# A transformer block on eight cores: one chain over 256 queries, or two over 128 each

## The chip, the cores and the metric

The kernel runs on the 8 NeuronCores of one Trainium2 chip. Each core has TensorE (PE: matmuls and transposes into PSUM), VectorE (DVE), ScalarE (ACT), GpSimd (POOL) and SyncE (SP), which only issues DMAs here. The engines run side by side, each takes its own instructions strictly in program order, and they wait for each other by semaphores. The time is device time of the slowest core, in microseconds (us). The cores exchange nothing.

## The reference

Two layers act on x (2 batches, 1024 tokens, 256 channels) with a context of 154 tokens, 16 heads of 16 channels.

```python
# layer 0
h = _ln(x, ln1_g, ln1_b)
q, k, v = h @ sa_wq + sa_bq, h @ sa_wk + sa_bk, h @ sa_wv + sa_bv   # q scaled, q and k rotated
x = x + _attn(q, k, v, causal=True) @ sa_wo + sa_bo
h = _ln(x, ln2_g, ln2_b)                                            # k, v from the context y
x = x + _attn(h @ ca_wq + ca_bq, y @ ca_wk + ca_bk, y @ ca_wv + ca_bv, causal=False) @ ca_wo + ca_bo
h = _ln(x, ln3_g, ln3_b)
x = x + gelu_tanh(h @ fc1_w + fc1_b) @ fc2_w + fc2_b
# layer 1, causal over the 154 context keys, no rotation
a = softmax(mask(Q K.T / 4)) V + x ; a = _layer_norm(a)
out = gelu(a @ W1.T + b1) @ W2.T + b2 + a
```

The MLPs are 1024 wide. Everything is float32.

## The kernel before

**Tiling.** Four cores share a batch. Core j owns the tokens 4n + j, so 256 queries in two tiles of 128 (tile 0 the earlier tokens), and computes keys and values of all 1024 tokens of its batch itself. Keys come in two halves of 512.

**Scores in bf16 parts.** Queries and keys are split into three bf16 parts each (`first` and `half` steps: cast, subtract, cast, subtract), and SP copies the parts into six interleaved rows per channel of the tensors `KA`, `KC` and `Q` (`place` steps, six DMAs each, L393), so that one matmul with 96 rows gives a float32-like product. Two more rows, 96 and 97, hold minus the row maximum of each query against rows of ones in the keys.

**Attention.** For each group of four heads: `max` steps (TensorE scores query-major L559/L563, VectorE reduces them, L792 with the causal mask, L794 without, L811 in the cross attentions), a `row` step (transposes the maxima, VectorE writes two bf16 rows L819/L820, SP copies them into `Q`), then `exp` steps (TensorE scores key-major L602 and masks L610, ScalarE takes the exponential), `pv` (values L638, four heads side by side in four column groups of the array), `evac` and `turn`, which transposes and divides.

**Order.** `order()` writes one list of steps, and each engine walks it and emits its part: causal attention `sa`, output projection `wo`, norm `ln2`, cross attention `ca`, `wo`, `ln3`, MLP 0 (`up`, `down`), transposes of x (`x3`), last attention `la`, `ln4`, MLP 1. All steps of a stage work on both query tiles at once, with 256 moving columns. PSUM banks circle in two rings, `work` (4) and `exp` (3).

**Matmuls of ones.** `keep_warm` (L443) puts matmuls of ones, 256 columns each, ahead of transposes and of maxima: 12, 10 or 30 at transposes (`WARM_TR`), 70 and 48 ahead of the first maximum of the two cross attentions, 2 at each of their maxima, and 38 in all at the first twelve causal maxima. 18 of 512 columns run at the start (L453).

The norms take a root on ScalarE (L884), a reciprocal and one correction step on VectorE (L766 to L777). Weights are loaded from ScalarE's queue.

## Time and profile before

| | |
|---|---|
| median of 2 runs | 218.91 us (217.17 and 220.64) |
| profiled execution, its time and its span | 218.8 us, 217.0 us |
| spans of the eight cores | 212.9 to 217.0 us |
| busy: PE, DVE, ACT, POOL | 177.0, 116.6, 77.6, 25.8 us |
| matmuls of ones behind the start | 274, 37.3 us busy |
| mean granted clock of TensorE, by core | 0.953 to 0.976 |

The rows come from one execution, on the core that took longest. Times in a timeline are counted from the span's start. In float32 one matmul of the program stands as two in the trace. A granted clock of 1.00 is 2.4 GHz, of 0.50 it is 1.2 GHz; values between are means over a window that holds both.

### The profile page before, as it was taken

The page shows a single profiled execution, that of the slowest core. Times are in us where ns is not written, and L with a number is a line of the kernel's source. Part 1 is how long each engine was busy: PE and PEld are TensorE (multiplying, and loading weights), DVE is VectorE, ACT ScalarE, POOL GpSimd, SP SyncE. Part 2 cuts the span into 40 slices and gives each one's busy share as a digit, 9 for nine tenths or more (in the row PEclk, how much of TensorE's full clock was granted, in tenths as well). Part 3 has the DMA queues.
Part 4 walks back from the last instruction along what each step waited for, and adds up shares of the span by engine and source line. Part 5 has one row for each costly group of instructions (what it writes and reads, how often), then busy time and mean ns, then how long its engine had stood idle before and what let it go on. Part 6 is the DMA issues. An engine that isn't in the chain of part 4 may idle for free.

```text
span 217.0 us, 3688 instructions; the slowest of 8 cores (212.9 to 217.0 us)
## 1 busy us (share of the span) xinstructions
PE 177.0 (82%) x1392; PEld 116.4 (54%) x1392; DVE 116.6 (54%) x300; ACT 77.6 (36%) x161; POOL 25.8 (12%) x29
## 2 busy tenths in 40 slices
PE   3767985886899989998697688798988697985993
PEld 1233554541345446467486533577867585454882
DVE  1976999989958996402392942070014187143001
ACT  2065023300234655781700066454341003755320
POOL 8910364000040000000000000001100000005000
PEclk9978999997559999999999999999999969999999
DMA  5970186740074210492005000005830500000001
GB/s 125 269 255 4 52 236 148 185 108 1 0 176 147 63 40 4 108 337 84 3 0 145 1 5 0 3 0 159 239 128 6 145 1 5 1 3 0 0 0 48
DMA packets 12281, 17.56 MB, mean 81 GB/s; under 512 B 1740, under 2 KB 7656, under 8 KB 12136
## 3 DMA queue, kind: packets, MB, share of 16 engines
q1 hardware_dynamic: 9416, 10.35, 17.7%
q10 hardware_dynamic: 2848, 6.97, 10.8%
q8 instruction: 11, 0.18, 0.3%
q14 instruction: 6, 0.05, 0.1%
HBM read 10.51 MB, written 0.26 MB: 50 GB/s over the span
## 4 chain that ended last, share of the span: by engine, by line
PE 49%; DVE 26%; issue 9%; DMA 6%; SPq 4%; ACT 3%; ACTq 1%; DVEq 0%
PE ps_o L638 9%; PE ps_work L653 7%; PE ps_exp L665 6%; PE ps_exp L602 6%; DVE swap L726 5%; SPq L393 3%; PE ps_work L559 3%; PE ps_work L494 3%; PE ps_work L443 3%; DVE mcol L811 3%; DMA KA<-part 2%; PE ps_work L645 2%; DVE rot L730 2%; DVE ps_work L792 2%; PE ps_work L474 2%
## 5 line engine op out<-in xcount | busy, mean ns | idle before, releaser
L941 ACT ACTIVATE probs<-ps_exp 128x512 f32<-128x512 f32 (+4 forms) x72 | 34.2, 501 | 72.2 <-PE ps_exp L610 49.0
L443 PE MATMUL ps_work<-ones 128*128 128x256 bf16 x274 | 37.3, 276 | 0.9 <-DVE mcol L792 0.8
L443 PEld LDWEIGHTS ps_work<-ones 128*128 128x128 bf16 x274 | 26.2, 99 | 6.6 <-DVE mcol L792 2.4
L792 DVE CUSTOM_DVE_ANT_0 ps_work<-ps_work,mask_wide 128x512 f32<-128x512 f32 x32 | 21.7, 708 | 3.3 <-PE ps_work L559 3.1
L559 PE MATMUL ps_work<-KA,Q_sa 96*128 96x512 bf16 x48 | 21.2, 450 | 1.2 <-DMA KA<-part 1.0
L811 DVE TENSOR_REDUCE mcol<-ps_work 128x2 f32<-128x308 f32 (+2 forms) x32 | 13.2, 464 | 9.6 <-PE ps_work L566 5.5
L844 DVE TENSOR_TENSOR x<-x,ps_exp 128x512 f32<-128x512 f32 x2 | 1.4, 689 | 31.6 <-PE ps_exp L665 31.6
L653 PE MATMUL ps_work<-hT_ln,w_up 128*128 128x256 f32 x64 | 16.2, 381 | 2.4 <-issue 2.4
L602 PE MATMUL ps_exp<-Q_sa,KA 98*128 98x256 bf16 (+7 forms) x128 | 17.2, 242 | 0.0
L665 PE MATMUL ps_exp<-w_down,hid 128*128 128x256 f32 x64 | 16.1, 379 | 0.0
L828 DVE RECIPROCAL rec<-ps_work 128x8 f32<-128x8 f32 x12 | 2.4, 204 | 23.6 <-PE ps_work L645 23.6
L638 PE MATMUL ps_o<-probs,V 128*17 128x256 f32 (+7 forms) x256 | 14.7, 305 | 0.3 <-ACT probs L941 0.3
L653 PEld LDWEIGHTS ps_work<-hT_ln,w_up 128*128 128x128 f32 x64 | 12.0, 190 | 4.4 <-issue 2.8
L955 ACT ACTIVATE hid<-ps_work,col 128x256 f32<-128x256 f32 x16 | 7.6, 473 | 18.4 <-PE ps_work L653 18.4
L1005 POOL TENSOR_TENSOR rot<-rot,part 128x1024 f32<-128x1024 f32 (+1 forms) x2 | 2.9, 1460 | 93.7 <-DVE part L738 93.7
L602 PEld LDWEIGHTS ps_exp<-Q_sa,KA 98*128 98x128 bf16 x128 | 10.0, 102 | 7.2 <-issue 4.6
L665 PEld LDWEIGHTS ps_exp<-w_down,hid 128*128 128x128 f32 x64 | 12.1, 190 | 1.9
L880 ACT ACT_TABLE_LOAD x9 | 11.5, 1283 | 0.9 <-PEq L1092 0.7
L610 PE MATMUL ps_exp<-mask,idb 128*128 128x64 bf16 (+1 forms) x56 | 11.7, 210 | 0.0
L726 DVE SCALAR_TENSOR_TENSOR swap<-ps_work,col,sinT 64x512 f32<-64x512 f32 (+2 forms) x20 | 11.4, 570 | 0.3
L794 DVE TENSOR_REDUCE mcol<-ps_work 128x1 f32<-128x512 f32 x16 | 10.2, 682 | 1.5 <-PE ps_work L559 1.3
L559 PEld LDWEIGHTS ps_work<-KA,Q_sa 96*128 96x128 bf16 x48 | 5.0, 104 | 10.0 <-issue 4.3
(130 smaller groups left out, 260.5 us busy)
## 6 DMA issues: line engine op xcount, KB each, us to landing
KA<-part SPq DMA_DIRECT2D x12, 256.0 KB, 3.9
Q_sa<-part SPq DMA_DIRECT2D x12, 128.0 KB, 2.7
w_up<-in_fc ACTq DMA_DIRECT2D x2, 512.0 KB, 7.6
w_down<-in_fc ACTq DMA_DIRECT2D x2, 512.0 KB, 10.1
w_down<-in_l1w ACTq DMA_DIRECT2D x2, 512.0 KB, 6.9
w_up<-in_l1w ACTq DMA_DIRECT2D x1, 1024.0 KB, 6.9
KC<-part SPq DMA_DIRECT2D x12, 80.0 KB, 7.3
Q_ca<-part SPq DMA_DIRECT2D x6, 128.0 KB, 2.4
```

What stands on the lines that cost most here:

```text
L443: pe.matmul(dst[:, 0:HALF], ones3[:, :], ones3[:, :].unsqueeze(1).to_broadcast([P, HALF // P, P]), start=True, stop=True)
L559: mm = pe.matmul(dst[:, :], q, head_of(KA[:, :, half], hh)[0:SROW, :], start=True, stop=True)
L602: mm = pe.matmul(dst[:, i * w:(i + 1) * w], kk, q, start=(i == 0), stop=(att == "ca"), skip_group_check=True)
L610: mm = pe.matmul(d, idb[:, :], m.unsqueeze(1).to_broadcast([P, nh, hi - lo]), start=False, stop=True, skip_group_check=True)
L638: mm = pe.matmul(ps_o[p0:p0 + HD + 1, n % 2, q0:LQ], v, pr, start=first, stop=last, skip_group_check=True)
L653: mm = pe.matmul(dst[:, 0:LQ], w_up[l][:, t, m * P:(m + 1) * P], hT[("ln3", "ln4")[l]][:, t, :], start=(t == 0), stop=(t == KT - 1))
L665: mm = pe.matmul(dst[:, t * E:(t + 1) * E], hid[:, nth["up", l, m] % 2, t * P:(t + 1) * P], w_down[l][:, m, :], start=False, stop=(m == NM ...
L726: ins = dve.scalar_tensor_tensor(shaped(swap[lo:lo + 64, f, 0:w]), shaped(src[hi:hi + 64, 0:w]), c0(bias, f, hi, hi + 64), angle(sinT, hi, ...
L792: ins = dve.tensor_tensor_reduce(src[:, :], src[:, :], mask_wide[:, :], 1.0, NEG, ALU.add, ALU.max, dst)
L811: ins = dve.tensor_reduce(mcol[:, n % NSLOT, 0, h:h + m, t], view[:, i:i + m, :], AX.X, ALU.max)
L880: act.activation(scratch[0:1, nth[s]:nth[s] + 1], eps[0:1, :], s[1])
L941: act.activation(dst, src, ACT.Exp, scale=SCALE).then_inc(free(s), 1)
```

## The change

The two query tiles become two chains of steps, `chain(0)` and `chain(1)`, each from the causal weighted sums to the store. Every step on queries now takes one tile, with 128 moving columns, except MLP 1, whose `up` and `down` steps stay common (`JOINT`). The maxima of each tile are separate threads. A table, `PLAN`, merges nine threads into one list: a word such as `b3` takes the next three steps of thread b.

- Tile 0 needs only the first half of the keys: its causal scores take key blocks 0 to 3, those of tile 1 all eight. Scores of 16 heads of a tile share one PSUM bank of sums, read once per attention.
- All matmuls of ones but the first 18 are gone.
- Biases of queries, context keys and both MLPs' hidden layers become matmuls of three bf16 rows with ones (`add_column_bias`, L541 in the order below); they were added on VectorE or in ScalarE's activation.
- The norms' inverse root is one power on POOL, followed by the same correction; ScalarE loads no table for roots. Sum and first subtraction of the rotated second keys and of tile 1's causal queries move to POOL and ScalarE (`POOL_SUM`), all splitting of keys too (`SPREAD`).
- The rows of ones of `KA` and `KC` come by DMA from a new input instead of fills on POOL.
- All loads are issued by SP, in the same list as the copies of parts and maxima.
- The ring `work` has 3 banks, and the `up` steps use the ring `exp`. The second half of x's keys is loaded behind the first rotation tables.

```diff
-WARM_TR = {"oT_sa": 12, "oT_ca": 12, "ln2": 10, "ln3": 10, "ln4": 30}
-WARM_WAIT = {"sa": {**dict.fromkeys(range(12), 2), 0: 8, 8: 10}, "ca": {0: 70}, "la": {0: 48}}
-WARM_MAX = {"sa": 0, "ca": 2, "la": 2}
-SA_LAG, CROSS_LAG = 22, 10
...
-LATE = (("k", 1), ("ctxk", 0), ("ca", 0), ("la", 0))
+RINGS = {"work": 3, "exp": 3}
+RING_OF = {"max": "work", "up": "exp", "exp": "exp", "row": "work", "turn": "work", "warm": "work", "tr": "work",
+           "proj": "work", "v": "work", "wo": "work", "ctxv": "work"}
+SPREAD = (("k", 0), ("k", 1), ("sa", 1), ("ctxk", 0), ("ctxk", 1))
+POOL_SUM = (("k", 1), ("sa", 1), ("ctxk", 0))
+JOINT = (False, True)
...
+        return [([h], half) for half in range(t + 1) for h in range(HG)]
+    return [([0, 1, 2], 0), ([3, 4, 5], 0), ([6, 7], 0)]
...
+        first = KBT * t
+        return [(hg, kbs) for hg in range(NHG)
+                for kbs in [(kb,) for kb in range(first + 2)] + [(first + 2, first + 3)]]
+    return [(hg, ("A",)) for hg in range(NHG)] + [(None, ("B",))]
...
+def maxima(att, t):
+    out = []
+    for g in range(groups(att)):
+        for u in range(len(max_units(att, t))):
+            out.append(("max", att, t, g, u))
+            if g and u == 0:
+                out.append(("row", att, t, g - 1))
+    return out + [("row", att, t, groups(att) - 1)]
...
+def weighted(att, t):
+    n = len(exp_units(att, t))
+    out = []
+    for u in range(n + PV_LAG):
+        if u < n:
+            out.append(("exp", att, t, u))
+        if u >= PV_LAG:
+            out.append(("pv", att, t, u - PV_LAG))
+    return out + [("evac", att, t), ("turn", att, t)]
+
...
+def mlp(l, t):
+    n = ups(t)
+    out = [("up", l, t, 0), ("up", l, t, 1)]
+    for j in range(n):
+        out += [("down", l, t, j)] + [("up", l, t, j + 2)] * (j + 2 < n)
     return out
...
+def chain(t):
+    return (weighted("sa", t) + [("tr", "oT_sa", t), ("wo", "sa", t), ("stats", "ln2", t), ("tr", "ln2", t)]
+            + project(("ca", t)) + weighted("ca", t)
+            + [("tr", "oT_ca", t), ("wo", "ca", t), ("stats", "ln3", t), ("tr", "ln3", t)] + layer(0, t)
+            + [("tr", "x3", t)] + project(("la", t)) + weighted("la", t)
+            + [("addatt", t), ("stats", "ln4", t), ("tr", "ln4", t), ("lnout", t)] + layer(1, t) + [("store", t)])
...
+def threads():
+    return {
+        "s": [("stats", "ln1", 0), ("warm", WARM_START), ("tr", "ln1", 0), ("tr", "ln1", 1)]
+             + project(("k", 0), [("proj", ("sa", 0), 0), ("first", ("sa", 0), 0)]) + [("place", ("sa", 0))]
+             + [("v", 0), ("v", 1)],
+        "r": [("stats", "ln1", 1), ("tr", "ln1", 2), ("tr", "ln1", 3)] + project(("sa", 1)) + project(("k", 1))
+             + [("v", 2), ("v", 3)],
+        "c": [("load", n) for n in ("context", "ca_wk", "ca_wv", "l1_wk", "l1_wv")] + project(("ctxk", 0)) + [("ctxv", 0)]
+             + project(("ctxk", 1)) + [("ctxv", 1), ("load", ("up1", 0)), ("load", ("up1", 1))],
+        "l": [("load", n) for n in ("x", "sa_wo", "ca_wq", "lnrow", "ca_wo", ("up0", 0), ("up0", 1), ("down0", 0), ("down0", 1),
+                                    "l1_wq", ("down1", 0), ("down1", 1))],
+        "m": maxima("sa", 0) + maxima("ca", 0) + maxima("la", 0),
+        "n": maxima("sa", 1) + maxima("ca", 1) + maxima("la", 1),
+        "u": [s for l in range(2) if JOINT[l] for s in mlp(l, None)],
+        "a": chain(0),
+        "b": chain(1),
+    }
+
+
+PLAN = """
+s4 r1 s3 r2 s4 c1 s1 r1 s2 r6 s2 r1 l1 r1 c1 m4 l1 c1 m8 r1 m2 r1 a1 c1 a1 n1 c1 a2 m2 n1 a2 m2 a1 c1 m1 r1 n1 m1 a1
+n1 a1 n1 a1 n1 c1 a1 n1 a2 n1 a3 n1 a1 n1 a1 n1 a1 n1 a1 c1 n1 a2 n2 a1 l2 n1 a1 n1 a1 b3 a1 b2 n1 b1 n1 l1 b1 a1 n1
...
+    for word in PLAN.split():
+        steps = left[word[0]]
+        out += steps[:int(word[1:])]
+        del steps[:int(word[1:])]
...
-            def keep_warm(dst, n):
-
-                once(s_ones3, 1)
-                for _ in range(n):
-                    pe.matmul(dst[:, 0:HALF], ones3[:, :], ones3[:, :].unsqueeze(1).to_broadcast([P, HALF // P, P]), start=True, stop=True)
...
-                    keep_warm(dst, WARM_TR.get(what, 0))
...
+                        add_column_bias(d, bias_row(bias)[:, f * P:(f + 1) * P], w, start=(f == 0))
...
-                    keep_warm(dst, (hg == 0 and WARM_WAIT[att].get(u, 0)) or WARM_MAX[att])
...
+            sp.dma_start(KA[SROW:SROW + 2].rearrange("r h c f n -> r (h c f n)").bitcast(F32), ones).then_inc(s_kones, 16)
+            sp.dma_start(KC[SROW:SROW + 2].rearrange("r l h f n -> r (l h f n)").bitcast(F32),
+                         ones[:, 0:HH * KT * LYP]).then_inc(s_kones, 16)
...
+                    if unit not in POOL_SUM:
                         after_read(dve, s)
                         link(dve.tensor_tensor(r, r, v, ALU.add))
...
-            pool.memset(KA[SROW:SROW + 2].rearrange("r h c f n -> r (h c f n)").bitcast(I32), TWO_ONES).then_inc(s_kones, 1)
...
+                elif k == "stats":
+
+                    z, nt = norms[s[1:]], tiles_of[s[1:]]
+                    pool.wait_ge(s_half, 1)
+                    pool.wait_ge(s_mv, z + 1)
+                    pool.tensor_tensor(root[:, z, 0:nt], base[:, z, 0:nt], minus_half[:, 0:1].to_broadcast([P, nt]), ALU.pow).then_inc(s_root, 1)
+                    pool.wait_ge(s_root, z + 1)
...
+                    if unit in POOL_SUM:
+                        after_read(pool, ("proj", unit, f))
+                        pool.tensor_tensor(r, r, piece(swap_of(unit), unit, f), ALU.add).then_inc(s_sumd[unit], 1)
+                        pool.wait_ge(s_sumd[unit], f + 1)
```

**TensorE, first causal maxima.** Before, matmuls of ones (L443) stand between the products of queries and keys (L559):

```order
L559 MATMUL ps_work<-KA,Q_sa 128x512
L443 MATMUL ps_work<-ones 128x256 x2
L559 MATMUL ps_work<-KA,Q_sa 128x512
L443 MATMUL ps_work<-ones 128x256 x2
L559 MATMUL ps_work<-KA,Q_sa 128x512
L443 MATMUL ps_work<-ones 128x256 x10
L559 MATMUL ps_work<-KA,Q_sa 128x512
L443 MATMUL ps_work<-ones 128x256 x2
L559 MATMUL ps_work<-KA,Q_sa 128x512
L443 MATMUL ps_work<-ones 128x256 x2
L559 MATMUL ps_work<-KA,Q_sa 128x512
L443 MATMUL ps_work<-ones 128x256 x2
```

In the changed kernel the products (L668) stand alone, with the maxima's transposes (L687), until tile 0's first exponentials (L724, mask L729):

```order
L668 MATMUL ps_work<-KA,Q_sa 128x512 x5
L687 MATMUL ps_work<-idf,mcol 4x128
L668 MATMUL ps_work<-KA,Q_sa 128x512 x4
L687 MATMUL ps_work<-idf,mcol 4x128
L668 MATMUL ps_work<-KA,Q_sa 128x512 x3
L724 MATMUL ps_exp<-Q_sa,KA 128x128 x4
L729 MATMUL ps_exp<-mask,idb 128x4x32
L724 MATMUL ps_exp<-Q_sa,KA 128x96 x4
L729 MATMUL ps_exp<-mask,idb 128x4x32
L668 MATMUL ps_work<-KA,Q_sa 128x512
L724 MATMUL ps_exp<-Q_sa,KA 128x64 x4
L729 MATMUL ps_exp<-mask,idb 128x4x32
```

The fillers are gone, and tile 0's exponentials begin behind twelve maxima.

**VectorE, ahead of the first maximum.** Before, all four steps of the second keys' split (L738 to L746) stand ahead of it (ISA L792):

```order
L730 TENSOR_TENSOR rot<-rot,swap 128x512
L724 SCALAR_TENSOR_TENSOR rot<-ps_work,col,cosT 128x512
L726 SCALAR_TENSOR_TENSOR swap<-ps_work,col,sinT 64x512 x2
L730 TENSOR_TENSOR rot<-rot,swap 128x512
L738 CAST part<-rot 128x1024
L742 TENSOR_TENSOR rot<-rot,part 128x1024
L744 CAST part<-rot 128x1024
L746 TENSOR_TENSOR part<-rot,part 128x1024
L792 ISA ps_work,mcol<-ps_work,mask_wide 128x512
L792 ISA mcol 128x1
```

In the change only the rotation's three products of each piece (L835, L837) are left there, behind those of tile 1's queries (L879, L881):

```order
L903 TENSOR_TENSOR parts<-rots,parts 128x256
L879 TENSOR_TENSOR rots<-ps_work,cosT 128x256
L881 TENSOR_TENSOR swaps<-ps_work,sinT 64x256 x2
L835 SCALAR_TENSOR_TENSOR rot<-ps_work,col,cosT 128x512
L837 SCALAR_TENSOR_TENSOR hid<-ps_work,col,sinT 64x512 x2
L835 SCALAR_TENSOR_TENSOR rot<-ps_work,col,cosT 128x512
L837 SCALAR_TENSOR_TENSOR hid<-ps_work,col,sinT 64x512 x2
L947 ISA ps_work,mcol<-ps_work,mask_wide 128x512
L947 ISA mcol 128x1
```

Sum and split have moved to POOL and ScalarE.

**TensorE, behind the causal attention.** Before, from the last turn over output projection (L516) and norm to the cross queries' projection (L494); L538 and L542 are context values:

```order
L443 MATMUL ps_work<-ones 128x256 x12
L474 MATMUL ps_work<-idf,a_sa 128x128 x4
L437 MATMUL ps_work<-bias,ones 128x512
L516 MATMUL ps_work<-w_sa_wo,hT_oT_sa 128x256 x4
L437 MATMUL ps_work<-bias,ones 128x256
L538 MATMUL ps_work<-w_up,cT 128x256 x2
L437 MATMUL ps_work<-bias,ones 128x256
L542 MATMUL ps_work<-w_up,cT 128x256 x2
L443 MATMUL ps_work<-ones 128x256 x10
L474 MATMUL ps_work<-idf,xn_ln 128x128 x4
L494 MATMUL ps_work<-hT_ln,w_ca_wq 128x256 x4
L443 MATMUL ps_work<-ones 128x256 x70
```

In the change, the two chains cross there: tile 1's output projection (w_sa_wo), turn and output projection of tile 0 (w_ca_wo), then the norms' transposes (L575) and tile 1's cross queries:

```order
L746 MATMUL ps_o<-probs,VB 17x128 x16
L536 MATMUL ps_work<-bias,ones 128x256
L637 MATMUL ps_work<-w_sa_wo,hT_oT 128x256 x2
L767 MATMUL ps_work<-idf,osb 128x128 x4
L575 MATMUL ps_work<-idf,a 128x128 x2
L536 MATMUL ps_work<-bias,ones 128x256
L637 MATMUL ps_work<-w_ca_wo,hT_oT 128x256 x2
L575 MATMUL ps_work<-idf,xn 128x128 x2
L541 MATMUL ps_work<-ones,bias 128x128
L614 MATMUL ps_work<-hT_ln,w_ca_wq 128x128 x2
L541 MATMUL ps_work<-ones,bias 128x128
L614 MATMUL ps_work<-hT_ln,w_ca_wq 128x128 x2
```

Instead of 92 matmuls of ones, tile 0's steps of one attention further on stand between those of tile 1.

## Rows read from the trace of the kernel before

**Rows 1.** The page, its parts 1 and 2: busy us of engines; granted clock.
```profile
PE 177.0 (82%) x1392; PEld 116.4 (54%) x1392; DVE 116.6 (54%) x300; ACT 77.6 (36%) x161; POOL 25.8 (12%) x29
...
PEclk9978999997559999999999999999999969999999
```

**Rows 2.** Instructions by line and form: count, busy us, mean ns, idle before.
```profile
L443 PE MATMUL ps_work<-ones 128*128 128x256 bf16 x274 | 37.3, 276 | 0.9 <-DVE mcol L792 0.8
```

**Rows 3.** Windows by stage: us, busy (instructions) PE, PEld, DVE, ACT, POOL; clock, DMA.
```profile
41.50:95.90 54.40, 48.13 (x519) 24.20 (x518) 40.75 (x111) 22.75 (x51) 2.90 (x4) 0.87 0.35 95
95.90:118.30 22.40, 17.60 (x130) 14.62 (x131) 9.73 (x26) 6.28 (x14) 0.00 (x0) 1.00 0.28 86
118.30:136.30 18.00, 14.62 (x160) 7.76 (x160) 9.73 (x30) 7.10 (x16) 0.00 (x0) 1.00 0.01 2
136.30:147.40 11.10, 8.85 (x59) 7.51 (x60) 4.75 (x17) 6.11 (x14) 0.79 (x1) 1.00 0.01 1
147.40:161.70 14.30, 14.27 (x65) 12.11 (x65) 0.00 (x0) 5.36 (x10) 0.79 (x1) 1.00 0.68 200
161.70:173.00 11.30, 7.85 (x61) 6.57 (x62) 3.90 (x7) 0.87 (x3) 0.00 (x0) 1.00 0.26 73
173.00:192.90 19.90, 17.82 (x189) 11.10 (x190) 10.08 (x30) 7.74 (x17) 0.00 (x0) 0.91 0.01 2
192.90:199.40 6.50, 4.31 (x37) 3.50 (x37) 3.75 (x14) 4.18 (x7) 1.66 (x3) 1.00 0.01 3
199.40:213.70 14.30, 14.25 (x65) 12.08 (x65) 0.01 (x1) 3.79 (x8) 1.15 (x2) 1.00 0.00 0
```

**Rows 4.** Timeline of VectorE, first keys and first maxima: start, duration.
```profile
17.86 0.75 DVE L724 SCALAR_TENSOR_TENSOR rot<-ps_work,col,cosT 128x512 f32<-128x512 f32 x1 [2.61 <-PE ps_work L494]
...
42.17 0.73 DVE L792 CUSTOM_DVE_ANT_0 ps_work<-ps_work,mask_wide 128x512 f32<-128x512 f32 x1
...
42.82 0.73 DVE L792 CUSTOM_DVE_ANT_0 ps_work<-ps_work,mask_wide 128x512 f32<-128x512 f32 x1
...
44.11 2.48 DVE L794 TENSOR_REDUCE mcol<-ps_work 128x1 f32<-128x512 f32 x4
...
51.30 0.28 DVE L820 SCALAR_TENSOR_TENSOR mrow<-ps_work,mrow 8x128 bf16<-8x128 f32 x1
```

**Rows 5.** Timeline around the placement of the cross queries, SP and PE.
```profile
112.80 3.70 SPq L393 DMA_DIRECT2D Q_ca<-part  x6
...
118.29 0.37 PE L563 MATMUL ps_work<-KC,Q_ca 96*128 96x154 bf16 x3 [1.49 <-DMA Q_ca<-part]
```

**Rows 6.** Timelines of POOL and of VectorE in the first microseconds.
```profile
2.18 6.92 POOL L974 MEMSET KA<- 2x8192 int32 x1
...
6.94 2.19 DVE L766 TENSOR_SCALAR nw<-mv 128x4 f32<-128x4 f32 x1
```

**Rows 7.** Timeline of TensorE in the causal attention, groups of four heads.
```profile
82.25 0.63 PE L638 MATMUL ps_o<-probs,V 128*17 128x256 f32 x8
82.81 0.34 PE L602 MATMUL ps_exp<-Q_sa,KA 98*128 98x192 bf16 x2
...
85.97 0.40 PE L602 MATMUL ps_exp<-Q_sa,KA 98*128 98x128 bf16 x4
86.20 0.22 PE L610 MATMUL ps_exp<-mask,idb 128*128 128x128 bf16 x1
...
87.26 0.41 PE L638 MATMUL ps_o<-probs,V 128*17 128x128 f32 x8
87.61 0.27 PE L602 MATMUL ps_exp<-Q_sa,KA 98*128 98x32 bf16 x4
```

**Rows 8.** Windows around the two falls of the granted clock.
```profile
51.50:57.50 6.00, 5.81 (x16) 1.79 (x15) 6.00 (x16) 0.73 (x2) 0.00 (x0) 0.51 0.01 1
...
60.00:65.20 5.20, 5.20 (x34) 2.09 (x33) 2.92 (x7) 1.70 (x5) 2.63 (x2) 0.50 0.77 191
...
175.00:178.00 3.00, 3.00 (x21) 2.34 (x19) 2.51 (x7) 0.00 (x0) 0.00 (x0) 0.52 0.00 0
```

More of the change, by code:

```diff
@@ new lines, in weighted, with project @@
+def weighted(att, t):
[7 more added lines that the diff above has]
+    return out + [("evac", att, t), ("turn", att, t)]
+PV_LAG = 2
+def project(unit, middle=()):
+    out = []
+    for f in range(pieces(unit)):
+        out += [("proj", unit, f), ("first", unit, f)]
+    out += list(middle)
+    if unit in SPREAD:
+        out += [("half", unit, f) for f in range(pieces(unit))]
+    return out + [("place", unit)]
@@ L197, in order, with build @@
     return out
[L200 removed]
+def build(nc, xk, xq, ctxT, sq, fcw, cols, rows, lnrow, ident, maskw, masks, trig, ones, out):
     ORDER = order()
```

1082 lines of the change are left out of this document (552 added, 530 removed).

## The prediction

> **What bounds the kernel now.** I read the page first. TensorE is busy for 82% of 217.0 us and nearly always at the full clock [rows 1], but 37.3 us of that are matmuls of ones [rows 2], so its real load is far smaller and waiting can be won back. The stage table shows where the time lies [rows 3]: projections of the keys to 41.5 us, causal attention to 95.9, and from there a single chain of eight stages. In the causal stage VectorE takes the maxima: one masked maximum starts every 0.65 us (42.17, 42.82), four plain ones take 2.48, so 0.62 each [rows 4]. 32 of the one and 16 of the other are 30.7 us of the stage's 40.75 us of VectorE. After 95.9 no engine bounds. Each stage waits for the one ahead: 22.4 us pass until the first cross-attention product, with only 9.73 us of VectorE; the six copies of one query tensor alone take 3.70 us to issue (112.80 to 116.50), and the matmul behind them starts at 118.29 [rows 3, 5]. Only the two MLP stages, 14.3 us each, are full of real matmuls [rows 3].
>
> **Up to the first maximum.** Before, it starts at 41.5 because VectorE first splits the second half of the keys into three parts; now POOL and ScalarE do that, and the first maximum needs only the first half and tile 0. The 6.92 us fill of the key tensor on POOL goes, under which VectorE's small steps stood still to 9.13 [rows 6]: about 1.8 us back, 0.5 of it spent again on the inverse root, now on POOL. Its price no row shows: from nothing (it takes the place of a root on ScalarE and a reciprocal) to some 2 us, the longest small step here (2.19). I take 0.5, nearer to the undisturbed ones, for each of four on the path. First keys on VectorE from about 16.5, two pieces at 3.3 us (three passes of 0.75 [rows 4], a sum of 0.7, a cast of 0.35), the two query tiles 3.3 and 1.5, second keys 4.5 without sum and split, and 2 us for collisions with POOL: 34.4. The copies of tile 0's queries land at about the same time, behind six key copies. I take 35: 6.5 us earlier.
>
> **Causal attention.** The number of maxima stays 48: 20.6 + 9.9 us. Eight pairs of row steps at 0.57 (two of the 0.28 us of [rows 4]) are 4.6, against four before; combining 0.8. To these VectorE now adds what tile 0 does further on: turn 0.7, context keys 2.4, and for the normalization and cross queries some 5.8 of the two-tile 9.73 us [rows 3]. Sum 44.8; from 35 on, with 2 more for in-order waits, VectorE ends at 82. TensorE's real work in that stretch is 38 us, hidden while the clock is full. The groups split in two cost little: four score matmuls of 128 columns take 0.23 us (85.97 to 86.20) and four value matmuls of 128 columns 0.35 (87.26 to 87.61) [rows 7], against 0.56 for 256 columns (82.25 to 82.81), so the 16 additional value groups add 2.3 us of TensorE, covered by VectorE here. Behind the last maximum two groups of heads of tile 1 and tile 0's cross products stand on TensorE, 10 us. The fillers of this stage go too. Before, two fillers stood at only the first twelve maxima; once they ended the clock fell at 51.5 and stayed at half to 65.2, for 5 us even while TensorE ran without a gap [rows 8]. Now the first 12 maxima stand alone again, so I expect the fall again, and price it at 3 us: during maxima alone half the clock is hidden (a maximum's matmul takes 0.43 of 0.65 us), during the first 5 to 6 us of mixed work it isn't. Tile 1's attention is then over at 82 + 3 + 10 = 95, practically where the common one ended. The gain is not here: it is that tile 0 is one attention ahead.
>
> **Behind it.** The end is set by tile 1 and, at the last MLP, by both. Per stage, from the widths of [rows 3]:
> - 22.4 to 21.3: passes over one tile save about 4.2 (VectorE 9.73 to some 6.5, and two of four products of 0.43, as 32 of them and a bias fill 14.3 us of the MLP), but six issues and their landing stay, and tile 0's table load, turn, add and normalization stand ahead on ScalarE and VectorE: 3.1 back.
> - 18.0 to 12.8: half of 9.73 us of maxima, then row copies (3), then half the weighted sum with tile 0's down matmuls in between (5).
> - 11.1 to 7.8: 22 fillers (22 x 0.11 = 2.4) and half the projection go.
> - 14.3 to 8.0: half of the MLP, plus eight bias matmuls of 0.11.
> - 11.3 to 9.8: half of projection and splits; the placement stays.
> - 19.9 to 12.5, as the cross-attention.
> - 6.5 to 6.0, then 14.3 to 15.2 (common, with 8 bias matmuls), then 3.3.
>
> Sum 96.7 against 121.1. Where 274 fillers lay no time is won by itself: the long rows of 70 and 48 hid under placements. TensorE would carry 65 us of real work in these 96.7: both MLPs 27.4 and 2.2 of bias, 32 value groups at 0.35, 11.2; scores 6.3; projections 5.8; maxima and masks 4.4; transposes 5.1; rest 2.6.
>
> The Trainium skill's page "TensorE: Matmul & The Clock Gate", section "Back-to-back issue gap", gives 81 ns for each 128-column matmul in a stream with weight loads, against the 57 ns that 0.23 us for four makes here [rows 7]; by it, the 160 score matmuls of 128 columns would cost 4 us more, and the sum would be some 205. The trace's row decides.
>
> **The clock behind it.** This is the largest unknown. With fillers the clock was 1.00 in all stages from 95.9 to 173.0 [rows 3]. Then it fell in spite of 48 of them and two at each maximum: 0.52 over 175 to 178 [rows 8]. Without any, TensorE has light stretches at tile 1's four hand-overs: the placements of cross and last queries, and the two normalizations where tile 0 has little to offer, above all ahead of the last MLP, where 30 fillers stood and only turns and transposes are left. Bounds: nothing, if the other tile is enough; and 65 us, if everything ran at 1.2 GHz. The nearest rows are the falls at 51.5 and 175, of 13.7 and some 3 us. Four falls with 4 us of dense work each at half the speed lose 2 us each: 8.
>
> **Sum.** 95 + 96.7 + 8 = 199.7 us of span. The profiled execution took 218.8 with 217.0 of span, so 1.8 more: **201.5 us**. That execution stands at the median of the two runs (218.91), so nothing is corrected. 201.5 is 8% less.
>
> **Rivals.**
> - *The clock doesn't matter.* If tile 0 fills tile 1's gaps, the 8 and the 3 us fall away: 190.5, and with a cheap inverse root 188. For it: 65 us in 97 is nearly the real density of the stages that held 1.00. Against it: the work isn't spread evenly.
> - *The fixed order couples the chains.* Every engine works in order, so a step of tile 0 that is late holds tile 1's behind it. One normalization on VectorE is 2.5 us; if each of the six hand-overs costs one more, 15 us go: 216, no difference that can be told. It speaks for it that x3's transposes of tile 0 stand behind tile 1's output projection on TensorE, and that loads of 512 KB share SP's queue with the small row copies.
> - *Slower: TensorE at 1.2 GHz bounds everything behind the attention.* Then 65 us become 130, more than the 96.7 of the chain: 95 + 130 + 3.3 + 1.8, some 230. It decides once more than about half of the work on tile 1's path runs at half clock. For it: the stretch to 65.2, where continuous work took 5 us to lift the clock [rows 8]. Against it: at half the clock TensorE is twice as busy, and the clock came back each time, within 3 us at 178.
> - *The change doesn't do what it says.* Excluded as far as the instruction order shows: no matmul of ones is left behind the first 18, and the chains do interleave. What it can't show is the waiting.
>
> The same page of the Trainium skill, in "Part 4: PE-mode transpose", says that transposes don't count as busy for the clock in the way of matmuls; it speaks for the slower case ahead of the last MLP. No row here separates the two.
>
> **How the numbers follow.** My forecast, some falls of the clock and modest coupling, 193 to 208: 0.60. The undisturbed case, 186 to 193: 0.17. Coupling, 212 to 223: 0.15. TensorE bound, over 223: 0.08. The likeliest gives 201.5. A range of 188 to 214 leaves out the slower case, most of the coupled one and a little below. Two per cent, 214.5 to 223.3, is about what a measurement of this kernel can tell from no change. Forecast, undisturbed and a fifth of the coupled case are faster: 0.80. The rest of the coupled case is 0.12, slower 0.08.
>
> **What would show it.** In the changed profile: the first maximum near 35; tile 1's last value matmul and evacuation near 95; fillers gone, TensorE's busy time down by 37 us less what half clock adds; granted clock 0.5 for ten to fifteen microseconds from about 38, and a few short falls later, one ahead of the last MLP; first up matmul of the common MLP near 180; VectorE busy time about as before. Wrong would be: a clock low over whole stages; VectorE idle among the causal maxima, waiting for TensorE; query copies that land over 4 us after their issue, behind weights; or POOL's inverse root at over 2 us, which enters four times.

## The result, and the profile after

The changed kernel takes **227.43 us** (median of 11 executions, 225.19 to 236.71), the kernel before 218.48 on the same chip (10, 217.17 to 220.93). The ratio is 1.038, 95% interval 1.032 to 1.044: slower, where 201.5 us was forecast. In some executions the cores of one die ran some per cent longer at a lower clock, whatever the kernel; the ratios and the times of the experiments leave those out, so that some rest on one or two executions. By its ratio the changed kernel stands at 226.8 us, and differences below are taken from ratios where there are two.

The page of the changed kernel, its parts 1 and 2; the rows of before are [rows 1]:

```profile
span 225.7 us, 4121 instructions; the slowest of 8 cores (218.8 to 225.7 us)
## 1 busy us (share of the span) xinstructions
PE 188.0 (83%) x1577; PEld 119.8 (53%) x1577; DVE 107.7 (48%) x302; ACT 72.2 (32%) x141; POOL 29.9 (13%) x45
## 2 busy tenths in 40 slices
PE   1964899599999999999679979668999598719994
...
PEclk9999589855699999999965556995559959976999
```

Without the ones (37.3 us, [rows 2]) TensorE is busy for 188.0 us, 11 more than with them. The clock line shows why: 5 and 6 stand in four places behind the attention, where [rows 1] had 9s but for a single 6.

The stages, as in [rows 3], now of tile 1's path on core 0 (span 218.8 us). The last row but one, 187.4 to 195.4, is the last normalization, the last the common MLP. Columns: the stretch, its length, then busy us of each engine, the granted clock, DMA share and GB/s:

```profile
core 0: us, PE busy (x) PEld busy (x) DVE busy (x) ACT busy (x) POOL busy (x), PEclk, DMA share, GB/s
37.30:98.60 61.30, 58.29 (x766) 33.99 (x766) 48.56 (x134) 30.21 (x62) 9.27 (x10) 0.94 0.44 116
98.60:123.70 25.10, 20.89 (x165) 14.51 (x163) 8.61 (x30) 6.98 (x15) 1.11 (x2) 0.78 0.11 33
123.70:138.80 15.10, 13.09 (x132) 9.16 (x130) 4.55 (x11) 6.50 (x12) 0.79 (x1) 0.68 0.11 29
138.80:147.90 9.10, 4.86 (x26) 3.20 (x26) 4.29 (x15) 2.13 (x6) 0.55 (x1) 0.95 0.04 11
147.90:165.00 17.10, 17.10 (x58) 13.02 (x58) 0.00 (x0) 2.68 (x4) 0.00 (x0) 0.53 0.10 24
165.00:174.90 9.90, 7.13 (x47) 4.71 (x46) 6.13 (x15) 0.38 (x1) 0.00 (x0) 1.00 0.16 40
174.90:187.40 12.50, 10.34 (x220) 7.17 (x218) 5.70 (x15) 8.57 (x19) 0.00 (x0) 1.00 0.48 148
187.40:195.40 8.00, 2.00 (x9) 1.01 (x9) 4.01 (x18) 2.16 (x6) 2.96 (x5) 0.74 0.10 38
195.40:215.50 20.10, 20.10 (x74) 13.67 (x73) 0.00 (x0) 2.39 (x4) 1.03 (x2) 0.85 0.00 1
```

| stage (tile 1's path) | forecast | changed, core 0 | repaired, core 5 (below) |
|---|---|---|---|
| attention over at | 95 | 98.6 | 96.1 |
| to its first cross product | 21.3 | 25.1 | 21.4 |
| cross-attention | 12.8 | 15.1 | 12.5 |
| to its first up product | 7.8 | 9.1 | 9.2 |
| its first MLP | 8.0 | 17.1 | 7.9 |
| to its first product of the last attention | 9.8 | 9.9 | 9.3 |
| last attention | 12.5 | 12.5 | 13.5 |
| last normalization | 6.0 | 8.0 | 7.5 |
| common MLP | 15.2 | 20.1 | 14.8 |
| store | 3.3 | 3.3 | 3.3 |
| clock, apart | 8 | in the rows | - |

So the 25.9 us between 227.4 and 201.5 are, but for rounding: 3.6 until the attention's end, 15.5 behind it (120.2 against 96.7 + 8), and 6.9 by which the slowest core is behind core 0. Most of the loss lies where up products run: 9.1 us in tile 1's MLP, 4.9 in the common one, and 3.8 ahead of the first cross product, where tile 0's ups stand on TensorE. That is 17.8 of the 23.5 us by which the rows exceed their forecasts.

Those ups in the changed kernel, TensorE's rows on core 4. A row "x4" is four passes over 128 columns, two for each f32 product; the one ahead of it adds the bias, a matmul of 3 rows by 128:

```profile
115.18 0.28 PE L541 MATMUL ps_exp<-ones,bias 3*128 3x128 bf16 x1
115.39 1.22 PE L783 MATMUL ps_exp<-hT_ln,w_up 128*128 128x128 f32 x4
116.55 0.28 PE L541 MATMUL ps_exp<-ones,bias 3*128 3x128 bf16 x1
116.76 1.22 PE L783 MATMUL ps_exp<-hT_ln,w_up 128*128 128x128 f32 x4
```

One step takes 1.37 us; in the forecast it was 0.54 (half of 0.865, and 0.11 for the bias). Half the clock is one part of that; the experiments show what else is, and what keeps the clock down.

### The profile page after: what moved, and what is told of

It reads as the page before. It is cut to its first block, busy times and chain, and to the rows that moved or that the text cites. A ratio compares the mean times of both kernels' runs of the same rounds, so it can differ in the third digit from the quotient of the medians.

```text
span 225.7 us, 4121 instructions; the slowest of 8 cores (218.8 to 225.7 us)
## 1 busy us (share of the span) xinstructions
PE 188.0 (83%) x1577; PEld 119.8 (53%) x1577; DVE 107.7 (48%) x302; ACT 72.2 (32%) x141; POOL 29.9 (13%) x45
## 4 chain that ended last, share of the span: by engine, by line
PE 68%; DVE 14%; DMA 5%; ACT 5%; issue 4%; SPq 2%; POOL 1%; DVEq 0%; POOLq 0%; ACTq 0%
PE ps_exp L783 13%; PE ps_o L797 8%; PE ps_o L758 7%; PE ps_exp L724 7%; PE ps_work L614 6%; PE ps_work L668 6%; PE ps_work L626 4%; DMA xkey<-in_xk 4%; PE ps_exp L541 2%; DVE mcol L958 2%; PE ps_work L584 2%; PE ps_work L575 2%; DVE ps_work L947 1%; POOL inverse_root L1119 1%; PE ps_work L670 1%
## 5 line engine op out<-in xcount | busy, mean ns | idle before, releaser
L1067 ACT ACTIVATE probs<-ps_exp 128x512 f32<-128x512 f32 (+1 forms) x60 | 33.0, 569 | 33.8 <-PE ps_exp L724 16.0
L783 PE MATMUL ps_exp<-hT_ln,w_up 128*128 128x128 f32 (+1 forms) x96 | 30.2, 462 | 0.0
L947 DVE CUSTOM_DVE_ANT_0 ps_work<-ps_work,mask_wide 128x512 f32<-128x512 f32 x32 | 21.4, 712 | 4.2 <-PE ps_work L668 4.0
L783 PEld LDWEIGHTS ps_exp<-hT_ln,w_up 128*128 128x128 f32 x96 | 21.2, 289 | 3.7 <-issue 0.5
L668 PE MATMUL ps_work<-KA,Q_sa 96*128 96x512 bf16 x48 | 19.9, 438 | 0.9 <-DVE mcol L947 0.6
L958 DVE TENSOR_REDUCE mcol<-ps_work 128x3 f32<-128x462 f32 (+1 forms) x24 | 13.0, 575 | 13.6 <-PE ps_work L670 12.9
L797 PE MATMUL ps_o<-w_down,hid 128*128 128x256 f32 x64 | 19.3, 461 | 0.0
L797 PEld LDWEIGHTS ps_o<-w_down,hid 128*128 128x128 f32 x64 | 14.6, 234 | 3.2 <-issue 0.7
L724 PE MATMUL ps_exp<-Q_sa,KA 98*128 98x128 bf16 (+3 forms) x192 | 16.3, 215 | 0.0
L758 PE MATMUL ps_o<-probs,V 128*17 128x128 f32 (+3 forms) x384 | 16.0, 258 | 0.0
L724 PEld LDWEIGHTS ps_exp<-Q_sa,KA 98*128 98x128 bf16 x192 | 12.4, 103 | 5.8 <-issue 4.2
L949 DVE TENSOR_REDUCE mlow<-ps_work 128x1 f32<-128x512 f32 x16 | 10.6, 682 | 3.2 <-PE ps_work L668 3.1
L626 PE MATMUL ps_work<-w_sa_wv,hkey 128*128 128x256 f32 x32 | 9.8, 458 | 0.0
L687 PE MATMUL ps_work<-idf,mcol 128*4 128x128 f32 (+1 forms) x16 | 5.1, 318 | 5.3 <-DVE mcol L958 3.4
L541 PE MATMUL ps_exp<-ones,bias 3*128 3x128 bf16 (+1 forms) x24 | 6.9, 288 | 2.9 <-ACT hT_ln L1040 2.0
```

Of the source, the lines that this page charges most:

```text
L541: pe.matmul(dst, row, one, start=start, stop=False, skip_group_check=True)
L626: mm = pe.matmul(dst[:, i * E:(i + 1) * E], hkey[:, j, tok:tok + P], w_sq["sa_wv"][:, j, :], start=False, stop=(j == KT - 1), skip_group_c ...
L668: mm = pe.matmul(dst[:, :], q, head_of(KA[:, :, half], hh)[0:SROW, :], start=True, stop=True)
L724: mm = pe.matmul(dst[:, at + h * w:at + (h + 1) * w], kk, head_of(Q[att, t], hh)[:, P - w:P], start=(at + h == 0), stop=True, skip_group_c ...
L758: mm = pe.matmul(ps_o[t][p0:p0 + HD + 1, (hg + 1) * P - w:(hg + 1) * P], v, probs[:, slot, at + h * w:at + (h + 1) * w], start=(u == 0 and ...
L783: mm = pe.matmul(d, w_up[l][:, c, m * P:(m + 1) * P], src, start=False, stop=(c == KT - 1), skip_group_check=True)
```

## The experiments

All edits are to the changed kernel unless it says the kernel before. Times are medians; in brackets the ratio to the kernel before on the same chip, with its interval where there is one.

### First four: is it the clock?

**before_bare**: the kernel before, its ones out.

```diff
-WARM_TR = {"oT_sa": 12, "oT_ca": 12, "ln2": 10, "ln3": 10, "ln4": 30}
+WARM_TR = {}
```

(and the same for those at the maxima). 

> The kernel before with the 274 matmuls of ones taken out and nothing else changed (the 18 at the start stay). Theory clock (the changed kernel lost because TensorE fell to 1.2 GHz behind the attention once the ones were gone): here too the granted clock falls behind the causal attention and is 0.50 for at least 20 of the 118 us behind 95.9, and the time rises by 8 to 22 us, to 226 to 240. Theory order (the changed kernel lost because each engine takes the two tiles' steps in a fixed order, or because TensorE has more and smaller matmuls): without its 37.3 us of ones this kernel waits no less and no more, 214 to 221 us.

Measured: 235.1 us, from one execution and so without an interval, 16.6 over the kernel before beside it (218.6). The clock of core 0 over one stretch behind the attention, in which TensorE was idle for 6.6 us:

```profile
117.00:150.00 33.00, 26.36 (x153) 12.34 (x154) 10.36 (x32) 9.91 (x19) 0.00 (x0) 0.50 0.03 9
```

So the ones were worth some 17 us in the old structure, and without them the changed kernel is some 8 us ahead of the old one. The rest of the change pays; taking the ones out costs more. What the two chains alone are worth no run separates.

**tail_fill**: 246 ones back at the hand-overs behind the attention.

```diff
+                for _ in range(FILL.get(s, 0)):
+                    pe.matmul(bank(s)[:, 0:256], ones3[:, 0:P], ones..., start=True, stop=True)
```

> The changed kernel with matmuls of ones (256 columns, 2 to 24 at a place) put back ahead of the steps behind the causal attention at which TensorE waits, and nowhere else. Theory clock: tile 0's up and down matmuls (16.5 us at half clock) and tile 1's (16 us) take 9.5 us each, the last MLP starts at full clock; of the 17 us some 3 go for ones that stand in the way, so 210 to 215 us and a granted clock of 1.00 from 60 to the end on the median core. Theory small matmuls: a stream of 128-column products cannot hold the clock whatever stands ahead of it; the clock is 1.00 at the first up matmul and 0.50 some microseconds into it, and the time stays at 221 to 228. Theory order: the clock is 1.00 and the time is 224 to 229 nevertheless.

The edit also takes each step's PSUM bank ahead of its other waits, so that the ones run during them.

Measured: 217.5 us (0.995, 0.990 to 1.000), 9.4 less. The clock is 1.00 nearly everywhere behind the attention, so products of 128 columns do hold it. But 217.5 is far from the 190.5 of my undisturbed case.

**early_fill**: three ones ahead of each of the first twelve maxima. 

> The changed kernel with three matmuls of ones ahead of each of the first twelve maxima, and nowhere else. If the fall at 41 to 60 us (slowest core) and 41 to 47 (core 0) comes from TensorE waiting for VectorE at these maxima, the clock stays at 1.00 there, the slowest core's causal attention ends some 5 us earlier and the other cores' 1 to 2 us: 222 to 226 us. If the fall costs nothing (TensorE catches up), 226 to 229.

Measured: 229.0 us (1.049, 1.039 to 1.060), no gain. The clock stays at 1.00 there, but on core 0 the stretch from the first maximum to tile 0's first B scores, just behind tile 1's last score group, is 63.3 us in place of 63.0. On core 3 of the changed kernel, at half clock until 60 us, those scores began at 105.2; here at 100.3. The whole time did not follow; other cores were the slowest then (core 5 with a span of 225.2).

**joint0**: the first MLP common too. 

> The changed kernel with the first MLP common to both tiles as well (256 columns a product, after tile 1's normalization; tile 0's last cross-attention steps are held behind it). Theory small matmuls: products of 256 columns lift the clock by themselves within about 5 us, as the last MLP does (0.50 until 202, then 1.00), so the 32.5 us of the two separate MLPs become 16 to 18; tile 1's cross-attention stands bare, its products no longer queue behind tile 0's up matmuls: 214 to 220 us. Theory order (what tile 0 hides is worth more): tile 1's stages lose their cover, 225 to 232 us.

Measured: 237.0 us (1.086, 1.074 to 1.097), a clear miss of my expectation. The joint MLP of core 0 took 143.2 to 165.0, ending when the two separate ones do (165.0), but tile 0's last-attention steps, which the separate order does meanwhile, then all follow: tile 1's last value group ended 16 us later. What tile 0 covers is worth more than the MLP's shape.

### Four more: how many ones, and what bounds the attention

**light**: 106 ones in place of 246, at the hand-overs (the 216 of the expectation are those of one buffer ring). 

> As tail_fill, but 106 matmuls of ones in place of 216. In tail_fill the ones stand for some 26 us on the chain that ended last. Theory A (they are more than the clock needs): the clock stays at 1.00 behind the attention and the chain gets shorter by what the ones stood in the way, 5 to 10 us: 208 to 213 us. Theory B (the hand-overs are waits anyway, the ones only fill them): the time stays at 216 to 219. Theory C (too few ones): the clock falls ahead of one of the MLPs again, 219 to 226.

Measured: 212.5 us (0.969, 0.962 to 0.975). That is theory A. In tail_fill the ones had become part of the chain: they stood for 12% of it on one line.

**fill_h1**, **fill_h2**: the ones of light at one hand-over alone. 

> The changed kernel with 32 matmuls of ones at tile 1's first hand-over alone, from the transposes of tile 0's cross-attention output to tile 1's first cross-attention scores. If one fall costs what the matmuls behind it show (tile 0's ups 11 us in place of 6.4, its downs 7.4 in place of 3.7, both ahead of or among tile 1's cross-attention), the time falls by 6 to 9 us, to 218 to 221, and the second MLP stage stays at 0.50. If the falls hide behind the other tile's waits, by under 3 us.

> The changed kernel with 29 matmuls of ones at tile 1's second hand-over alone, from the turn of its cross-attention output to its first up matmuls. Tile 1's MLP stands alone on its path there: 16 us at half clock, 9.5 at full, so the time falls by 5 to 7 us, to 220 to 222; the stretch of tile 0's MLP stays at 0.50. If the time is set elsewhere, by under 3 us.

Measured: 221.4 (1.012, 1.005 to 1.020) and 221.8 us (1.011, 1.004 to 1.018), so 5.7 and 5.9 off, of light's 15. My 2 us for a fall was a third of that.

**bf16_values** and **bf16_early** (values and exponentials in bf16; the second with early_fill's ones).

```diff
-        probs = sb("probs", [P, NPROB, HG * P])
+        probs = sb("probs", [P, NPROB, HG * P], BF16)
```

> The changed kernel with the exponentials and the values in bf16 (a change of the computation, to take work from TensorE alone: the value matmuls go through once, not twice). Theory TensorE bounds the causal attention (it is busy without a gap from 48 to 100 us at full clock): 48 causal value groups of 0.35 us cost about half, 8 us less, and tile 1's attention ends at 92 to 95 in place of 100 on an undisturbed core; with the cross-attentions' groups the whole time falls by 6 to 11 us, to 216 to 221. Theory VectorE bounds it, as I predicted: its end moves by less than 2 us and the time by less than 4.

> The bf16 values of bf16_values with the ones of early_fill at the first twelve maxima (exponentials and values in bf16 change the computation). In bf16_values the end of the causal attention stayed near 101 on most cores, but their clock was at 0.50 from 39 to 58; on the one core that kept it the stretch from first maximum to the end was 59 us in place of 63. With the clock held on all: theory TensorE bounds the causal stage, tile 0's first cross-attention B scores (just behind tile 1's last value group) begin at 94 to 97 in place of 100; theory VectorE bounds it, at 99 to 101. The whole time stays at 222 to 229, since the MLPs behind are still at half clock.

Measured: 226.3 and 229.1 us. With the clock held, tile 0's first B scores begin 58.6 us after the first maximum (37.6 to 96.2, core 0), against 62.3 in early_fill (37.5 to 99.8, core 2). Some 8 us of TensorE's work (my estimate above) were taken out and 3.7 came back, between the two theories: most likely, though not shown, TensorE and VectorE bound the causal attention by turns. Without the held clock little came back on six of eight cores: they were at 0.50 from about 40 to 57 or later, and their last maximum began at 87.5 to 89.4 us. In the changed kernel it began at 85.1 to 87.7, but on core 3 at 90.7.

### Four: the bias and the order

**actbias** and **light_actbias**: the bias of the ups back on ScalarE, as before.

```diff
-                        add_column_bias(d, row, P, start=(i == 0), n=n)
...
+                        ins = act.activation(hid_of(t, j)[:, z], bank(s)[:, z], FUNC["up", l],
+                                             bias=c0(("fc1_b", "l1_b1")[l], j * CH // P // n + i))
```

> The same move of the up bias in the changed kernel, with no ones added. It tells why the stream of up matmuls of 128 columns did not lift the clock in 10 to 16 us of unbroken work (the down matmuls and the common MLP, of 256 columns, lifted it in 4 to 7): if the bias matmuls between the groups are the reason, the clock is 1.00 within 7 us of the first up matmul of each tile, and the time falls by 8 to 13 us, to 215 to 219. If the products of 128 columns themselves are, the clock stays at 0.50 through both tiles' ups, and the time falls by the bias alone, 3 to 7 us, to 220 to 224.

> Light, with the bias of the up products added by ScalarE in the activation (one activation for each 128 rows of the hidden layer, as in the kernel before) in place of one bias matmul for each 128 rows on TensorE. I priced these bias matmuls at 0.11 us each. In tail_fill a bias matmul and the four up matmuls behind it take 1.27 us at 256 columns, where four alone took 0.86 before, so 0.41 each: of the 24, all but some of tile 0's lie on tile 1's path, so 6 to 8 us go and 0.5 to 2 come back for ScalarE's shorter and more activations: 205 to 209 us. If they cost 0.11 each, 2 us go and are eaten up: 211 to 214.

Measured: **213.3 us** for actbias, with no ones behind the start, and 209.6 (0.955, 0.946 to 0.965) for light_actbias, only 2.9 under light. That was the turn of the study: in the kernel without ones, 24 bias matmuls that I had priced at 2.6 us in all are worth 14 (213.3 is 0.973 of the 219.3 beside it). The 32 passes of one tile took 6.6 us on core 1, and the clock, 0.50 until 119, rose before they ended:

```profile
113.77 6.63 PE L781 MATMUL ps_exp<-hT_ln,w_up 128*128 128x128 f32 x32 [0.95 <-issue]
```

At full clock, in light_actbias (core 0), the same 32 take 3.8, so 0.12 for one pass of 128 columns: my price by columns was right.

```profile
146.09 3.84 PE L792 MATMUL ps_exp<-hT_ln,w_up 128*128 128x128 f32 x32 [0.46 <-ACT hT_ln L1049]
```

**ups_later**: tile 0's ups behind tile 1's cross-attention maxima on TensorE. 

> The changed kernel with tile 0's two up steps moved on TensorE from ahead of tile 1's cross-attention maxima to behind their last transpose. If the fixed order couples the tiles (tile 1's query copies land at about 119, but its maxima wait for tile 0's ups until 123.7 at half clock), the maxima begin 4 us earlier; then tile 0's ups stand between tile 1's maxima and its scores, which they delay by 10 us less the row copies they hide, so tile 1's cross-attention ends about when it did: 225 to 229 us. If the coupling were the main loss, 220 to 223.

Measured: 235.6 us (1.074, 1.069 to 1.079), slower than I expected of either theory. TensorE then stood idle for 7.12 us waiting for the query copies, which is the wait that tile 0's ups fill in the given order. At this place the order doesn't couple the chains to their harm; it is needed.

### The last six: what about the bias?

**before_bias3** and **before_bias128**: the kernel before, with the bias of the ups as a matmul on TensorE, of 3 rows or of 128 (125 of them zero).

```diff
+                    row = bias3[0:3, BIAS_ROWS.index(...), m * P % E:m * P % E + P]
+                    pe.matmul(dst[:, 0:LQ], row, ones3[0:3, :]..., start=True, stop=False)
```

> The kernel before with one part of the change alone: the bias of the 16 up steps is added by a matmul of 3 rows on TensorE, 256 columns, ahead of each step's four products, and no longer by ScalarE. At my price (0.11 us) 1.8 us more, at that of tail_fill's rows (0.41 each) 6.5 us more, to 225 us; the clock stays at 1.00 in both MLPs, since ones stand ahead of them.

> As before_bias3, but with the bias operands on all 128 rows, 125 of them zero in the bias. If the number of rows makes the price, a step's pitch falls back to 0.97 us from 1.27 and the time is 1.8 us over that of the kernel before; if it is the switch between a bf16 and an f32 product, it costs the same 0.41 as with 3 rows.

Measured: 228.4 us (1.041, 1.032 to 1.050) and 220.7 (one execution). TensorE's rows, first with 3 rows, then with 128; the clock is full in both:

```profile
161.16 0.28 PE L654 MATMUL ps_work<-ones,bias 3*128 3x256 bf16 x1
161.37 1.13 PE L656 MATMUL ps_work<-hT_ln,w_up 128*128 128x256 f32 x4
162.34 1.03 PE L668 MATMUL ps_exp<-w_down,hid 128*128 128x256 f32 x4
163.30 0.28 PE L654 MATMUL ps_work<-ones,bias 3*128 3x256 bf16 x1
```

```profile
157.81 0.27 PE L654 MATMUL ps_work<-ones,bias 128*128 128x256 bf16 x1
157.92 1.03 PE L656 MATMUL ps_work<-hT_ln,w_up 128*128 128x256 f32 x4
158.79 1.03 PE L668 MATMUL ps_exp<-w_down,hid 128*128 128x256 f32 x4
159.65 0.27 PE L654 MATMUL ps_work<-ones,bias 128*128 128x256 bf16 x1
```

A step with its down takes 2.14 us with 3 rows and 1.84 with 128, 1.73 with no bias matmul (two groups of 0.865). So the bias costs 0.41 us at 3 rows and 0.11 at 128. One part of the change alone makes the kernel before slower by 9 us; 16 such matmuls account for 6.6 of them.

**wide_zero**: in the changed kernel 128 rows of zeros in place of the up bias. 

> The changed kernel with each of its 24 up bias matmuls replaced by one of the same columns and place on 128 rows, with zeros for the bias (so the up bias is left out of the computation). If the 3 rows keep the clock at 0.50, it rises within 7 us of the first up matmul of each tile as in actbias, and the time is 216 to 222; if any bf16 matmul between the groups does, it stays at 0.50 and the time at 226 to 229.

Measured: 212.2 us (0.967, 0.955 to 0.980). The matmul stands where it did and has the same type; only its rows and values differ, and the up bias is left out. So it is the 3 rows, not the change between bf16 and f32.

**rows128**: nothing left out, every bias operand on 128 rows. That takes in the biases of outputs and values, whose matmuls had 128 rows in the kernel before (L437) and have 3 in the changed one (L536).

```diff
-        bias3 = sb("bias3", [3, len(BIAS_ROWS), E], BF16)
+        bias3 = sb("bias3", [P, len(BIAS_ROWS), E], BF16)
-                return bias3[0:3, BIAS_ROWS.index(name), :]
+                return bias3[:, BIAS_ROWS.index(name), :]
...
+            pool.memset(bias3[:, :, :]..., 0).then_inc(s_bclear, 1)
```

> The changed kernel in full, with the bias operands of all its bias matmuls (24 in the ups, 16 in the projections of queries and context keys, those of values and outputs) on 128 rows in place of 3, the other 125 zero, which the kernel before had too. POOL clears them at the start, some 2 us earlier work for it. If the 3 rows are the main cause, a tile's eight up steps pitch at 0.56 us in place of 0.80 at full clock, the clock rises within 4 us of the first, and the time is 211 to 215 us, 2 to 4% under the kernel before. If what the zeros of wide_zero left out mattered, 220 or more.

Measured: **207.9 us (0.949, 0.946 to 0.953)**, in place of 227.4, and less than I expected. One tile's ups on core 4, as above for the changed kernel; the clock rises at about 116.4:

```profile
113.86 1.17 PE L784 MATMUL ps_exp<-hT_ln,w_up 128*128 128x128 f32 x4
114.82 0.31 PE L542 MATMUL ps_exp<-ones,bias 128*128 128x128 bf16 x1
114.93 1.17 PE L784 MATMUL ps_exp<-hT_ln,w_up 128*128 128x128 f32 x4
...
117.42 0.22 PE L542 MATMUL ps_exp<-ones,bias 128*128 128x128 bf16 x1
117.48 0.66 PE L784 MATMUL ps_exp<-hT_ln,w_up 128*128 128x128 f32 x4
117.98 0.22 PE L542 MATMUL ps_exp<-ones,bias 128*128 128x128 bf16 x1
```

A step takes 1.07 us at half clock (1.37 with 3 rows) and 0.56 at full (0.80 with 3 rows, in light, from 114.69 to 115.48 below). The weight loads (PEld) tell where the 0.24 may go. First light with 3 rows (core 0), then rows128 (core 4):

```profile
114.69 0.23 PE L549 MATMUL ps_exp<-ones,bias 3*128 3x128 bf16 x1
...
115.48 0.09 PEld L549 LDWEIGHTS ps_exp<-ones,bias 3*128 3x128 bf16 x1
115.48 0.23 PE L549 MATMUL ps_exp<-ones,bias 3*128 3x128 bf16 x1
115.64 0.19 PEld L794 LDWEIGHTS ps_exp<-hT_ln,w_up 128*128 128x128 f32 x1
115.64 0.38 PE L794 MATMUL ps_exp<-hT_ln,w_up 128*128 128x128 f32 x1
```

```profile
117.31 0.10 PEld L542 LDWEIGHTS ps_exp<-ones,bias 128*128 128x128 bf16 x1
117.42 0.53 PEld L784 LDWEIGHTS ps_exp<-hT_ln,w_up 128*128 128x128 f32 x4
117.87 0.10 PEld L542 LDWEIGHTS ps_exp<-ones,bias 128*128 128x128 bf16 x1
```

With 128 rows the bias's weights are loaded from 117.31, 0.11 ahead of its matmul (117.42), and the ups' from 117.42, 0.06 ahead of theirs. With 3 rows both loads begin only with their own matmul: nothing is loaded under the work ahead. The Trainium skill's page "TensorE: Matmul & The Clock Gate", section "LDWEIGHTS (loading the stationary operand)", says that a load's time goes by columns, not rows; the rows agree, 0.09 for 3 rows and 0.10 for 128. The same page of the Trainium skill, in "Why this matters for your kernels", says that a matmul of 32 rows takes the time of one of 128. Here the matmul alone does too (0.28 and 0.27), but its place in the stream costs 0.41 against 0.11, and that is what was paid.

**best** (actbias with light's ones, 28 more at two waits for copies, 4 at the last normalization and 20 at the first maxima) and **rows128_fill** (the same ones on rows128). 

> The changed kernel with both causes removed: the up bias on ScalarE, and ones at the hand-overs as in light, with 14 more at each of two waits for copies at which light_actbias lost the clock (ahead of tile 1's first cross-attention maximum and its first scores of the last attention), and one or two at each of the first twelve maxima, where single cores keep 0.50 for 20 us. If these causes are the whole loss, no core is at 0.50 behind the attention for over 6 us, and the time is 202 to 207 us, 6 to 8% under the kernel before. If something else bounds the slowest core, 208 to 213.

> rows128 with the matmuls of ones of best. If both causes are the whole loss, the clock is 1.00 nearly throughout behind the attention and the time is 203 to 209 us; ScalarE keeps its few long activations, so it should be level with best or 1 us ahead of it.

Measured: 208.0 us (206.7 and 209.4) and **202.6 us** (201.8 and 203.3; kernel before 219.15, no interval from so few), the fastest of the study. Its stages behind the attention, core 5:

```profile
96.10:117.50 21.40, 18.05 (x200) 13.91 (x200) 8.49 (x30) 9.17 (x18) 1.11 (x2) 1.00 0.11 29
117.50:130.00 12.50, 10.80 (x141) 7.57 (x141) 4.49 (x11) 4.51 (x10) 0.80 (x1) 1.00 0.19 54
130.00:139.20 9.20, 7.30 (x56) 5.60 (x56) 4.20 (x15) 2.13 (x6) 0.55 (x1) 1.00 0.04 10
139.20:147.10 7.90, 7.90 (x57) 7.33 (x57) 0.09 (x1) 2.68 (x4) 0.00 (x0) 1.00 0.20 52
147.10:156.40 9.30, 7.42 (x54) 5.20 (x53) 6.13 (x15) 0.38 (x1) 0.00 (x0) 1.00 0.16 43
156.40:169.90 13.50, 12.38 (x239) 9.00 (x237) 5.65 (x14) 8.65 (x19) 0.00 (x0) 1.00 0.47 151
169.90:177.40 7.50, 5.42 (x47) 4.52 (x48) 4.05 (x19) 2.20 (x5) 2.46 (x4) 1.00 0.05 15
177.40:192.20 14.80, 14.80 (x74) 12.22 (x73) 0.00 (x0) 2.39 (x4) 1.54 (x3) 1.00 0.00 1
```

Its widths, 99.4 us with the store, stand beside the forecast's 96.7 in the table above. Core 5 is one of the quicker cores of this execution, with a span of 195.5 us; the slowest, core 0, spans 201.6, with the clock at 0.83 and 0.88 over 96 to 108 and 0.80 over 168 to 174. No term of my sum stands for that spread.

## Why the prediction was wrong, step by step

**The step that failed is the bias.** "Plus eight bias matmuls of 0.11" stands in two terms of my sum. The 0.11 is what one of the ones [rows 2] takes in a row of them (30 took 3.44 us, from 193.10 in the kernel before), and they have 128 rows; the bias operands of the diff have 3. What it adds measured 0.32 us at 128 columns (0.80 less four passes of 0.12; 0.08 with 128 rows) and 0.41 at 256, at full clock, and at half clock 0.30 more than one of 128 rows. The shape was in the diff (`bias3[0:3, ...]`), and no row of the trace before had such a matmul. The rule that I gave myself, to bound an operation that the trace doesn't show from both sides, I applied to POOL's root and not to this one. With all bias matmuls on 128 rows the same kernel runs at 207.9 us, inside my range.

**The clock term depended on it.** I priced four falls at 8 us. With 128 rows it is about that: rows128 to rows128_fill is 5.3 us. With 3 rows it is 15 (the changed kernel to light): there the ups don't end a fall, and in tile 1's MLP the clock was 0.53 over 17.1 us in which TensorE had no idle time. It was the rival "TensorE at 1.2 GHz bounds everything behind the attention", to which I gave 0.08 with 230 us. Its mechanism came out: by the clock column above, 48 of the 120 us behind the attention were at half clock (each row's length times twice what its clock lacks to 1.00), and in the MLPs TensorE bounds. The sign of being wrong that I had named, a clock low over whole stages, is there. Its size for the whole tail did not come: TensorE was busy for 95.5 us there, not for 130. I had held against it that the clock "came back each time"; those times were at products with no such matmul between them.

**Until the attention's end.** The first maximum started at 37.3 (forecast 35), the last of VectorE's causal maxima was over at 86.5 (82), the end was 98.6 (95) on core 0. VectorE ended 49 us after the first maximum where I had 47; its work was less than my sum (42.5 us, I had 44.8), its waits more (6.7, I had 2). TensorE was busy for 46.2 us of these 49, where I had 38 and expected VectorE to cover it, and for all of the 12.1 behind. A score group of 128 columns takes 0.33 us where a value group follows and 0.23 where a mask does. These are some 82 ns and 57 ns for one matmul. I took 57; the 81 ns of the Trainium skill that I put beside it ("TensorE: Matmul & The Clock Gate", section "Back-to-back issue gap") was right for the first kind.

The fall at the first maxima came, but on core 0 it lasted only from 42 to 47 us, where I had ten to fifteen, and early_fill, which takes it away, gained nothing. On core 3 it lasted until 60, and there TensorE at half clock did hold VectorE back:

```profile
48.00:54.00 6.00, 6.00 (x33) 3.83 (x32) 3.17 (x9) 1.09 (x2) 0.00 (x0) 0.50 1.05 262
54.00:60.00 6.00, 6.00 (x31) 3.30 (x29) 2.69 (x6) 0.60 (x1) 0.85 (x1) 0.50 0.12 43
```

VectorE has 5.9 us of work in these 12, 10.1 on core 0, and core 3's attention ends some 5 us after core 0's. But core 6, with a fall as short as core 0's, spans 224.1 us, so that core 3's long fall stands for at most 1.6 of its 225.7. Core 6 began its maxima 2.2 us after core 0 and had one more fall (0.87 over 177 to 190, where core 0 had 1.00). So the 6.9 us are a spread of cores that has more than one source, and my sum had no term for it. Why one core stays down for 18 us and another for 5 with the same program stays open; bias matmuls of 3 rows stand in core 3's stretch too (at 51.05 and 52.65), and in rows128, which has none, no core was at 0.50 behind 51, but one execution doesn't show that they are the cause.

**What held.** POOL's inverse root took 0.67 us in the mean of eight (I had 0.5). Query copies landed in 2.0 us. No coupling by the order shows: both moves of it that I tried cost time, 10 us in joint0 and 8 in ups_later. Products go by their columns, the widths of the repaired kernel's core 5 are within 2 us, and with full rows the kernel without ones is inside the range. That it then needs ones to come to 202.6 was no part of the forecast, which had 201.5 without them.

## What to carry to other kernels

Price an added matmul by its shape, rows included, and if the trace has none of that shape, bound it from above too: here 3 rows instead of 128 made it three to four times as dear and went with a clock that stayed down, 19 us in all. Pad such operands with zero rows, or leave the bias to an engine that is idle. And look at what the matmuls of ones do for the clock before they go: they were worth some 17 us before, 15 with the 3-row matmuls and 5 in the repaired kernel, and beyond a number they are themselves the chain (246 gave 217.5 us, 106 gave 212.5).
